# A graph network's first pass: how SyncE fetches 87 pieces of the edge list, and where VectorE computes their first ranks

## The chip, the cores and the metric

The kernel runs on one core of one Trainium2 chip. The metric is the device time of one execution in microseconds (us), and the time of a kernel is the median of its runs. TensorE is called PE in the profile, VectorE DVE, ScalarE ACT, GpSimd POOL and SyncE SP; SPq is SP's own sequencer.

## What is computed

There are 100,000 nodes with 96 numbers each, and 50,000 edges, sorted by their destination. Two graph convolutions with tanh and a normalization are followed by one edge-message layer. The part that matters here is the very first step: each row of `x` is normalized, cut at zero, and written to a table in device memory, from which the first convolution gathers.

```python
h = jnp.maximum(_layernorm(x, axis=-1), 0.0)
x = x + _L0_gnn_ref(h, edge_index, ...)      # two layers: norm-weighted segment sums, tanh, normalization
h = jnp.maximum(_layernorm(x, axis=-1), 0.0)
x = x + _L1_gnn_ref(h, edge_index, edge_attr_96, ...)   # relu(h[src] + edge_attr), segment sum, two projections
```

In the first convolution every row is also scaled by the inverse root of its node's degree, so the degrees have to be known before the first row is written.

## The kernel before

**Tiling.** The nodes are cut into 98 blocks of 1,024 rows: 128 partitions with 8 rows each. A block of `x` is 128 x 768 numbers (384 KB). Its row in `table0` has one column more, so a block that is stored is 128 x 776 numbers (388 KB).

**The stages.** First the degrees are counted (`degrees`, VectorE and TensorE), while ScalarE counts how many edges lie below each of 87 chosen nodes (`counted`). TensorE sums these counts over the partitions (`RANKED`). Then comes the first pass over the 98 blocks, in which TensorE has almost nothing to do: SyncE loads a block, VectorE takes its statistics (`moments`, L901) and, for four blocks at a time, computes scale and shift (`small0`), GpSimd scales four of the eight rows (`spread`, L842), ScalarE the other four and the cut at zero (L1238, L1241), and SyncE stores it (L677). The three layers follow; the first waits until the whole of `table0` is stored.

**The edge list in pieces.** The edges' rows are read once more in 87 pieces, each of 3 to 18 runs of 128 edges. Where a piece begins is its first rank: VectorE computes all 87 in `find_starts` (seven small instructions, L981 to L994) into `starts`. SyncE reads one of them into a register with `value_load` (L672) and starts a transfer from the copy of the edge list in device memory (`edges`) to `edge_got` (L673). When all 87 have landed, VectorE converts them (`take_rows`), TensorE turns them, VectorE checks them against bands of nodes (`take_edges`), and a flag is raised (`raise_flag`) that sends all engines on their way into the layers.

**What sets the order.** All transfers of the first pass stand in SyncE's one program, in order. The first 20 blocks are loaded at once, into the 20 tiles of `x0_f`. After that turn k of the loop does, in this order: the fetches of pieces that belong to this turn, each with its own `value_load`; a wait for `applied` (ScalarE has finished block k); the store of block k; the load of block k + 20 into the tile that became free. Turns 0 to 9 fetch two pieces each, turns 10 to 76 one each, and turns 77 to 97 none. From turn 78 on there is also nothing left to load. The first turn waits for `STARTS`, which VectorE signals in `find_starts`.

**The rings.** ScalarE writes into `rows_f`, three tiles of four blocks. Before it begins a batch of four blocks, it waits until the batch three places back is stored; VectorE, which writes one column of the same tile (L925), waits likewise. VectorE's `small0` of a batch also waits until ScalarE has finished the block ahead of the batch before (`applied`).

**VectorE's side work.** The table `asides` says after which block's statistics VectorE does something else: the roots of the degrees after blocks 1 and 7, `find_starts` after 2, the weights of layer 1 after 16 and 20, `take_rows` after 90, `take_edges` after 93 and `raise_flag` after 96.

Of the kernel before, what the change touches and what calls it, by code (L numbers as in the profile page):

```python
# [227 lines left out]
def gnn_kernel(nc, x, src, dst, edge_attr, w0, b0, g0, be0, w1, b1, g1, be1, mw1, mb1, mw2, mb2, out):  # L228
# [3 lines left out]
    ALU = mybir.AluOpType  # L232
    ACT = mybir.ActivationFunctionType
    AX = mybir.AxisListType
    ds = bass.ds

    N, D = x.shape
    E = src.shape[0]
    P, S = 128, 8
# [11 lines left out]
    COLS = BLOCKS * S  # L251
# [15 lines left out]
    SLOTS, SUPERS, PAIRS, QUAD_N = plan.slots, len(plan.pins), len(plan.pairs), len(plan.quads)  # L267
# [6 lines left out]
    WHOLE = E // P // P * P  # L274
    FULL = E // P
    FIRST_COLS = 16 * S
    LAST_E, APART, EARLY = 2048, 1 << 17, 10
    assert GROUPS4 == 4 and WHOLE == 3 * P and BLOCKS % 2 == 0 and HALF % S == 0 and SUPERS <= 128 and all(plan.pairs_at) and plan.at.index(BLOCKS - 1) >= X_RING + Y_RING

    table_d, table_w = (nc.dram_tensor(n, (PADDED, w), fp32, kind="Internal").ap()  # L280
# [6 lines left out]
    edges = nc.dram_tensor("edges", (2, 4 * P * P), i32, kind="Internal").ap()  # L287
# [47 lines left out]
    with ctx:  # L335
# [19 lines left out]
        lin_in, fast_weights, dst_in, src_in = sem("lin_in"), sem("fast_weights"), sem("dst_in"), sem("src_in")  # L355
# [14 lines left out]
        with fast:  # L370
# [10 lines left out]
            starts = sb("starts", [1, SUPERS], i32)  # L381
# [9 lines left out]
            with early:  # L391
                held.append(early)
                ones = sb("ones", [P, P])
                edge_rows, edge_rowsf = sb("edge_rows", [P, 4, P], i32), sb("edge_rowsf", [P, 4, P])
# [15 lines left out]
                src_edge, next_edge = sb("src_edge", [P, 4, P], i32), sb("next_edge", [P, 4, P], i32)  # L410
# [215 lines left out]
        def prologue_sync(sp):  # L626
# [28 lines left out]
            for i in range(BLOCKS + ring0):  # L655
# [9 lines left out]
                if i >= ring0:  # L665
                    k = i - ring0
                    if k == 0:
                        sp.wait_ge(edges_kept, 16 * 2)
                        sp.wait_ge(dve_part, STARTS)
                    for j in range(2 * k, 2 * k + 2) if k < EARLY else range(k + EARLY, min(k + EARLY + 1, SUPERS)):  # L670
                        t_n, slot = plan.tiles_of[j], plan.slot_of[j]
                        r = sp.value_load(starts[0:1, j:j + 1], min_val=0, max_val=E)  # L672
                        sp.dma_start(edge_got[slot % P:slot % P + t_n, slot // P, :, :],  # L673
                                     edges[:, ds(r, P * t_n)].rearrange("k (t e) -> t k e", e=P)).then_inc(dst_in, 16)
                    sp.wait_ge(applied, k + 1)
                    sp.wait_ge(cols_done, k // 4 + 1)
                    sp.dma_start(rows(table0, plan.at[k]), row_slabs(k, D + 1).rearrange("p s d -> p (s d)")  # L677
                                 ).then_inc(stored[k // 4 % 3], 16)
# [168 lines left out]
        def vector_parts(dve):  # L847
# [130 lines left out]
            def find_starts():  # L978
# [14 lines left out]
                dve.tensor_copy(starts[:, :], held_f[:, :]).then_inc(dve_part, 1)  # L993
                dve.scalar_tensor_tensor(out=same_f[:, :], in0=held_f[:, :], scalar=0.0, in1=start_f[:, :], op0=ALU.add,  # L994
                                         op1=ALU.is_equal, accum_out=same_n[:, :])
                dve.wait_ge(src_in, 16 * 6)
                dve.scalar_tensor_tensor(out=ahead[:, :], in0=edge_rows[:, :, :].rearrange("p g e -> p (g e)"), scalar=0.0,
                                         in1=next_edge[:, :, :].rearrange("p g e -> p (g e)"), op0=ALU.add,
                                         op1=ALU.is_le, accum_out=ahead_n[:, :])

            def gain_w1():
                dve.wait_ge(fast_weights, 16 * 12)
# [5 lines left out]
                dve.tensor_copy(w1a_f[D:D + 2, :], ps[3][0:2, 0, 0:D])  # L1008

            def take_rows():  # L1010
                dve.wait_ge(dst_in, 16 * SUPERS)
                dve.tensor_copy(dst_rowsf[:, :, :], edge_got[:, :, 0, :]).then_inc(dve_part, 1)
                dve.tensor_copy(src_rowsf[:, :, :], edge_got[:, :, 1, :]).then_inc(dve_part, 1)
# [14 lines left out]
            def raise_flag():  # L1028
# [1 line left out]
                dve.tensor_scalar(in_band[:, :], ps[2][0:1, 1, 0:1], float(2 * E + P * COLS + SUPERS + 4 * P * P), None, ALU.is_equal  # L1030
                                  ).then_inc(dve_part, 1)

            asides = {1: lambda: roots(0, FIRST_COLS, 1), 2: find_starts, 7: lambda: roots(FIRST_COLS, COLS, 2),
                      16: gain_w1, 20: take_w1, 90: take_rows, 93: take_edges, 96: raise_flag}

            def first_pass():
                for i in range(BLOCKS):
# [1260 lines left out]
```

## Time and profile before

| what | value |
| --- | --- |
| median of 3 runs | 2480.91 us (2480.69 to 2481.69) |
| the profiled execution | 2492.03 us, span 2490.2 us |
| busy shares of the span | PE 80%, DVE 77%, ACT 81%, POOL 65% |
| granted TensorE clock, mean | 0.900 |
| moved by DMA | 522.43 MB, mean 210 GB/s |
| first pass: first store to first load of layer 0 | 69.3 us to 308.20 us |

The profiled execution took 11.1 us more than the median of the unprofiled runs. The busy shares are means over stages with different limits: the first pass, some 240 us, has hardly any PE work, and the layers from 308 us on have PE at the centre.

### The profile page before, as it was taken

What the parts mean: (1) busy time and instruction counts of PE and PEld (TensorE: products, weight loads), DVE (VectorE), ACT (ScalarE), POOL (GpSimd) and SP (SyncE); (2) the same over time, 40 slices, a digit from 0 to 9 for tenths busy, and PEclk for the clock granted to TensorE, in tenths of its full rate; (3) what the DMA queues carried; (4) which work ended last, traced back from release to release, by engine and by line L of the source; (5) the groups of instructions that cost most, each with busy time, mean ns of one, the idle gap of its engine ahead of it and who ended that gap; (6) DMA issues with size and microseconds to landing.
All of it is one profiled execution on the core that took longest, in us unless ns stands there. A gap on an engine that the chain in (4) does not pass through costs nothing.

```text
span 2490.2 us, 51429 instructions
## 1 busy us (share of the span) xinstructions
PE 1991.7 (80%) x15172; PEld 1829.4 (73%) x15172; DVE 1905.8 (77%) x5423; ACT 2014.7 (81%) x5755; POOL 1626.0 (65%) x3140
## 2 busy tenths in 40 slices
PE   5000089999999986888888988881999999999997
PEld 4000089989999986888878888881888888878876
DVE  8866567877886854899999998976776777676664
ACT  6777758988988945889889797945999999998891
POOL 6876677777777745777765766433776757474450
PEclk9999999989988957999899797955999999998985
DMA  4699878988988925466666565623566656564551
GB/s 170 210 315 315 297 239 306 337 285 300 340 286 283 343 89 204 147 212 213 204 204 214 189 210 168 199 78 126 172 184 181 179 171 178 171 181 142 149 148 52
DMA packets 260579, 522.43 MB, mean 210 GB/s; under 512 B 98195, under 2 KB 101269, under 8 KB 260281
## 3 DMA queue, kind: packets, MB, share of 16 engines
q1 hardware_dynamic: 218057, 452.74, 53.6%
q0 software_dynamic: 42240, 66.32, 10.9%
q8 instruction: 130, 2.13, 0.4%
q14 instruction: 152, 1.25, 0.2%
HBM read 323.16 MB, written 196.52 MB: 209 GB/s over the span
## 4 chain that ended last, share of the span: by engine, by line
PE 46%; DVE 25%; ACT 14%; issue 5%; POOL 4%; DMA 3%; SPq 3%; POOLq 0%; DVEq 0%; ACTq 0%
PE ps L1433 21%; PE ps L1449 6%; PE ps L1468 6%; PE ps L1478 6%; PE ps L1417 6%; DVE hot_ L1085 5%; DVE stat_a_ L901 4%; DVE stat_b_ L901 4%; ACT rows_f_ L1280 3%; DVE rows_f_ L1161 3%; ACT y_f_ L1268 3%; POOL got_f_ L831 2%; DVE y_f_ L1152 2%; ACT rows_f_ L1238 2%; DVE low_f_ L1057 2%
## 5 line engine op out<-in xcount | busy, mean ns | idle before, releaser
L831 POOL DMA_INDIRECT got_f_<-table,src_of x1320 | 1407.2, 1066 | 724.5 <-issue 359.8
L1433 PE MATMUL ps<-hot_,high_f_ 128*98 128x96 f32 (+43 forms) x3648 | 925.2, 294 | 133.3 <-DVE hot_ L1085 131.3
L1433 PE MATMUL ps<-hot_,low_f_ 128*98 128x96 f32 (+43 forms) x3648 | 898.3, 288 | 0.0
L1433 PEld LDWEIGHTS ps<-hot_,high_f_ 128*96 128x96 f32 (+1 forms) x3648 | 679.5, 186 | 175.1 <-DVE low_f_ L1057 74.2
L1433 PEld LDWEIGHTS ps<-hot_,low_f_ 128*96 128x96 f32 (+1 forms) x3648 | 680.7, 187 | 9.0
L1085 DVE TENSOR_SCALAR hot_<-node_at,dst_of 128x544 fp32r<-128x544 f32 (+41 forms) x1380 | 620.3, 480 | 86.3 <-PE ps L1433 85.3
L1268 ACT ACTIVATE y_f_<-ps,ds 128x96 f32<-128x96 f32 x1568 | 405.3, 463 | 73.9 <-PE ps L1449 73.3
L1256 ACT COPY z_f_<-ps 97x1024 f32<-97x1024 f32 (+2 forms) x294 | 317.8, 1081 | 125.3 <-PE ps L1433 124.2
L901 DVE BATCH_NORM_STATS2 stat_a_<-y_f_ 128x6 f32<-128x192 f32 x976 | 306.7, 350 | 6.7 <-ACT y_f_ L1268 6.1
L1289 ACT ACTIVATE y_f_<-y_f_,shift_a_,rstd_a_ 128x96 f32<-128x96 f32 x784 | 295.4, 530 | 0.0
L1334 ACT ACTIVATE x_f_<-in_f_ 128x96 f32<-128x96 f32 x784 | 291.2, 462 | 0.0
L1417 PE MATMUL ps<-ident_f,in_f_ 128*97 128x128 f32 (+1 forms) x1568 | 225.2, 291 | 47.7 <-DMA in_f_<-table 47.7
L1057 DVE TENSOR_TENSOR low_f_<-got_f_,high_f_ 128x396 fp32r<-128x396 f32 (+6 forms) x234 | 125.2, 535 | 168.7 <-ACT high_f_ L1301 168.5
L1280 ACT ACTIVATE rows_f_<-y_f_,scale_a_ 128x96 f32<-128x96 f32 x784 | 238.2, 591 | 0.0
L1478 PEld LDWEIGHTS ps<-mw2a_f,rows_f_ 97*128 97x128 f32 x1568 | 197.2, 197 | 52.6 <-issue 52.6
L1301 ACT CAST high_f_<-got_f_ 128x396 fp32r<-128x396 f32 (+6 forms) x234 | 131.4, 615 | 127.9 <-DMA got_f_<-table,src_of 87.2
L1417 PEld LDWEIGHTS ps<-ident_f,in_f_ 128*97 128x97 f32 (+1 forms) x1568 | 197.6, 180 | 48.0 <-DMA in_f_<-table 48.0
L1449 PE MATMUL ps<-w1a_f,z_f_ 99*128 99x96 f32 x1568 | 221.9, 302 | 0.0
L1449 PE MATMUL ps<-w0a_f,z_f_ 97*128 97x96 f32 x1568 | 209.9, 291 | 0.0
L1449 PEld LDWEIGHTS ps<-w1a_f,z_f_ 99*128 99x128 f32 x1568 | 209.6, 215 | 0.0
L1449 PEld LDWEIGHTS ps<-w0a_f,z_f_ 97*128 97x128 f32 x1568 | 197.8, 205 | 0.0
L1322 ACT ACTIVATE got_f_<-got_f_ 128x96 f32<-128x96 f32 x440 | 166.6, 465 | 36.3 <-DMA got_f_<-table,src_of 36.3
(139 smaller groups left out, 2507.8 us busy)
## 6 DMA issues: line engine op xcount, KB each, us to landing
x_f_<-in_x SPq DMA_DIRECT2D x147, 384.0 KB, 4.6
table<-rows_f_ SPq DMA_DIRECT2D x98, 396.0 KB
in_f_<-table SPq DMA_DIRECT2D x98, 396.0 KB
table<-rows_f_ SPq DMA_DIRECT2D x98, 392.0 KB
in_f_<-table SPq DMA_DIRECT2D x98, 392.0 KB
table<-rows_f_ SPq DMA_DIRECT2D x98, 388.0 KB
in_f_<-table SPq DMA_DIRECT2D x98, 388.0 KB
skip<-x_f_ SPq DMA_DIRECT2D x97, 384.0 KB, 5.0
```

The source lines that it names most:

```text
L831: pool.indirect_dma_start(out=got_f[g][:, u * w:(u + 1) * w], out_offset=None, in_=table[:, :], in_offset=bass.IndirectOffsetOnAxis(ap=src ...
L901: last = dve.bn_stats(st[:, c:c + 2, :].rearrange("p c k -> p (c k)"), tile[:, s:s + 2, :].rearrange("p c d -> p d c"))
L1085: dve.tensor_scalar(hot_view(slot, pw), node_at[:, :, 0:pw], float(first), dst_of[:, c:c + 1], ALU.add, ALU.is_equal).then_inc(hot_ready_f, 1)
L1256: act.copy(z_f[i % 2][0:w, :].rearrange("p (h c) -> p h c", h=2), ps[done % 2][0:w, :, :]).then_inc(evicted, 1)
L1268: last = act.activation(y_f[i % Y_RING][:, s, :], ps[2 + i % 2][:, s // 4, k:k + D], ACT.Tanh, scale=ds2[:, i * S + s, 0:1])
L1280: last = act.activation(to[:, s, 0:D], y[:, s, :], ACT.Copy, scale=scale_a[n % 2][:, c:c + 1])
L1289: last = act.activation(y[:, s, :], y[:, s, :], ACT.Identity, bias=shift_a[n % 2][:, c:c + 1], scale=rstd_a[n % 2][:, c:c + 1])
L1334: last = act.activation(x_f[i % X_RING][:, s, :], own[:, s, 0:D], ACT.Relu, bias=own[:, s, D:D + 1], scale=own[:, s, D + 1:D + 2])
L1417: last = pe.matmul(acc[0:w, s // 4, k:k + P], own[:, s, 0:w], ident_f[:, :], start=s % 4 == 0, stop=False, is_transpose=True, skip_group_c ...
L1433: last = pe.matmul(acc[0:w, h, :].rearrange("m (s p) -> m s p", p=P)[:, :, p0:p0 + pw], part[:, u * wide_w:u * wide_w + w], hot_view(slot, ...
L1449: last = pe.matmul(to[:, s // 4, s % 4 * D:(s % 4 + 1) * D], z_f[i % 2][0:w, s * P:(s + 1) * P], (w0a_f, w1a_f)[layer][:, :], start=True, ...
L1478: last = pe.matmul(ps[3][:, s // 4, s % 4 * D:(s % 4 + 1) * D], hid_f[i % 2][:, s * P:(s + 1) * P], mw2a_f[:, :], start=True, stop=True)
```

## The change

Three things are changed, all in the first pass.

1. SyncE reads the first ranks of eight pieces with one instruction into eight registers, each still with its two bounds instructions, and then starts the transfers of these pieces one by one without a further load. There are 11 such loads where there were 87.
2. The fetches stand elsewhere. Turn 0 fetches 16 pieces ahead of the first store, and the turns after it fetch four pieces in three turns, so that the last piece is fetched in turn 54 and not in turn 76.
3. On VectorE `find_starts` stands after the statistics of block 0, ahead of the first roots. The count `ahead` is taken out of it and moved into `take_rows`. `take_rows`, `take_edges` and `raise_flag` follow blocks 78, 82 and 87, where they followed 90, 93 and 96.

```diff
-    LAST_E, APART, EARLY = 2048, 1 << 17, 10
+    LAST_E, APART, EARLY, AT_ONCE = 2048, 1 << 17, 16, 8
...
-                    for j in range(2 * k, 2 * k + 2) if k < EARLY else range(k + EARLY, min(k + EARLY + 1, SUPERS)):
+                    for j in range(EARLY) if k == 0 else range(EARLY + 4 * (k - 1) // 3, EARLY + 4 * k // 3):
+                        if j >= SUPERS:
+                            continue
+                        if j % AT_ONCE == 0:
+                            _, first_edge = nc.values_load_multi_w_load_instructions(
+                                starts[0:1, j:min(j + AT_ONCE, SUPERS)], engines=(mybir.EngineType.SP,),
+                                min_val=0, max_val=E)
                         t_n, slot = plan.tiles_of[j], plan.slot_of[j]
-                        r = sp.value_load(starts[0:1, j:j + 1], min_val=0, max_val=E)
                         sp.dma_start(edge_got[slot % P:slot % P + t_n, slot // P, :, :],
-                                     edges[:, ds(r, P * t_n)].rearrange("k (t e) -> t k e", e=P)).then_inc(dst_in, 16)
+                                     edges[:, ds(first_edge[j % AT_ONCE], P * t_n)].rearrange("k (t e) -> t k e", e=P)
+                                     ).then_inc(dst_in, 16)
...
             def take_rows():
                 dve.wait_ge(src_in, 16 * 6)
                 dve.scalar_tensor_tensor(out=ahead[:, :], in0=edge_rows[:, :, :].rearrange("p g e -> p (g e)"), scalar=0.0,
                                          in1=next_edge[:, :, :].rearrange("p g e -> p (g e)"), op0=ALU.add,
                                          op1=ALU.is_le, accum_out=ahead_n[:, :])
...
-            asides = {1: lambda: roots(0, FIRST_COLS, 1), 2: find_starts, 7: lambda: roots(FIRST_COLS, COLS, 2),
-                      16: gain_w1, 20: take_w1, 90: take_rows, 93: take_edges, 96: raise_flag}
+            asides = {0: find_starts, 1: lambda: roots(0, FIRST_COLS, 1), 7: lambda: roots(FIRST_COLS, COLS, 2),
+                      16: gain_w1, 20: take_w1, 78: take_rows, 82: take_edges, 87: raise_flag}
```

**SyncE, before:** two turns of the loop after turn 10, each with one fetch (the load of the rank, its two bounds instructions, the address, the transfer), one store and one load of `x`.

```order
L672 TENSOR_LOAD starts
L672 ISA x2
L673 REGISTER_ALU
L673 DMA edge_got<-edges 4x2x128
L677 DMA table<-rows_f_ 128x776
L681 DMA x_f_<-in_x 128x768
```

**SyncE, changed:** the last two of the sixteen fetches of turn 0, its store and load, and turn 1, in which a load of eight ranks stands.

```order
L678 REGISTER_ALU
L678 DMA edge_got<-edges 4x2x128
L678 REGISTER_ALU
L678 DMA edge_got<-edges 4x2x128
L683 DMA table<-rows_f_ 128x776
L687 DMA x_f_<-in_x 128x768
L674 TENSOR_LOAD starts
L674 ISA x16
L678 REGISTER_ALU
L678 DMA edge_got<-edges 6x2x128
L683 DMA table<-rows_f_ 128x776
L687 DMA x_f_<-in_x 128x768
```

Seven of eight fetches have shrunk to the address and the transfer; the eighth brings one TENSOR_LOAD and sixteen bounds instructions.

**VectorE, before:** `find_starts` follows the statistics of block 2 (the names are the ranks on their way to `starts`), with `ahead` at its end.

```order
L975 TENSOR_TENSOR ds<-ds,deg_f 128x128
L901 BN_STATS stat_a_<-x_f_ 128x6 x4
L981 SCALAR_TENSOR_TENSOR rank_f<-ps,rank_of 1x87
L984 SCALAR_TENSOR_TENSOR least_f<-zero_row,rank_f 1x87
L987 TENSOR_TENSOR start_f<-least_f,tiles_behind 1x87
L989 TENSOR_TENSOR held_f<-start_f,start_lo 1x87
L991 TENSOR_TENSOR held_f<-held_f,start_hi 1x87
L993 CAST starts<-held_f 1x87
L994 SCALAR_TENSOR_TENSOR same_f,same_n<-held_f,start_f 1x87
L997 SCALAR_TENSOR_TENSOR ahead,ahead_n<-edge_rows,next_edge 128x512
```

**VectorE, changed:** the same place after the statistics of block 0.

```order
L964 TENSOR_SCALAR deg_f<-ps 128x8 x2
L907 BN_STATS stat_a_<-x_f_ 128x6 x4
L987 SCALAR_TENSOR_TENSOR rank_f<-ps,rank_of 1x87
L990 SCALAR_TENSOR_TENSOR least_f<-zero_row,rank_f 1x87
L993 TENSOR_TENSOR start_f<-least_f,tiles_behind 1x87
L995 TENSOR_TENSOR held_f<-start_f,start_lo 1x87
L997 TENSOR_TENSOR held_f<-held_f,start_hi 1x87
L999 CAST starts<-held_f 1x87
L1000 SCALAR_TENSOR_TENSOR same_f,same_n<-held_f,start_f 1x87
L907 BN_STATS stat_a_<-x_f_ 128x6 x4
L971 RECIPROCAL recip_f<-root_f 128x128
```

The seven instructions have passed the roots and two blocks' statistics, and L997 of before no longer stands among them.

## Rows read from the trace of the kernel before

**Rows 1.** The page, part 4: the chain that ended last, by engine.
```profile
PE 46%; DVE 25%; ACT 14%; issue 5%; POOL 4%; DMA 3%; SPq 3%; POOLq 0%; DVEq 0%; ACTq 0%
```
**Rows 2.** Busy time by stretch: start:end, length, engines, granted clock, DMA share, GB/s.
```profile
20.00:30.00 10.00, 8.96 (x120) 8.49 (x119) 10.00 (x11) 10.00 (x51) 9.21 (x225) 1.00 1.05 393
83.00:107.00 24.00, 0.48 (x2) 0.09 (x2) 21.26 (x103) 23.90 (x62) 24.00 (x171) 1.00 0.67 217
107.00:277.00 170.00, 0.00 (x0) 0.00 (x0) 99.74 (x495) 126.11 (x336) 123.12 (x550) 1.00 0.93 311
277.00:290.00 13.00, 2.44 (x16) 1.87 (x16) 12.46 (x51) 10.02 (x28) 5.22 (x13) 1.00 1.01 372
560.00:600.00 40.00, 39.95 (x349) 38.84 (x347) 31.42 (x95) 40.00 (x139) 31.34 (x29) 1.00 0.98 335
310.00:890.00 580.00, 548.83 (x4558) 536.77 (x4559) 447.79 (x1323) 500.54 (x1680) 451.45 (x422) 0.93 0.87 297
```
**Rows 3.** Timeline of SyncE: start, duration, queue, line, operation, transfer, count.
```profile
134.84 0.31 SPq L673 DMA_DIRECT2D edge_got<-edges  x1
135.25 0.33 SPq L677 DMA_DIRECT2D table<-rows_f_  x1
135.62 0.42 SPq L681 DMA_DIRECT2D x_f_<-in_x  x1
137.16 0.31 SPq L673 DMA_DIRECT2D edge_got<-edges  x1
```
**Rows 4.** SyncE's lines: duration ns min/median/max, first and last start us.
```profile
L672 SPq TENSOR_LOAD <-starts x87: 461/768/1567, 60.8 to 273.8; - x87
...
L673 SPq DMA_DIRECT2D edge_got<-edges x87: 303/311/411, 61.8 to 275.0; - x87
...
L677 SPq DMA_DIRECT2D table<-rows_f_ x98: 319/327/1231, 69.3 to 305.9; - x98
...
L681 SPq DMA_DIRECT2D x_f_<-in_x x50: 422/432/1057, 9.8 to 258.1; - x50
```
**Rows 5.** The chain of waits between 53 and 320 us, by line.
```profile
by line: ACT rows_f_ L1238 17.2%; SPq L672 13.4%; DMA table<-rows_f_ 12.2%; issue 7.0%; SPq L681 5.9%; DVE stat_a_ L901 5.7%; POOL y_f_ L842 5.6%; ACT rows_f_ L1241 5.1%; SPq L673 5.0%; POOL x_f_ L842 4.3%; SPq L677 4.1%; POOL got_f_ L831 2
```
**Rows 6.** Who waited for whom, 53 to 310 us: in total, times, longest.
```profile
DVE rows_f_ L925 <- DMA table<-rows_f_: 66.6, 17, 5.4
...
ACT rows_f_ L1238 <- DMA table<-rows_f_: 43.5, 16, 3.8
```
**Rows 7.** Timeline of VectorE around the ranks: start, duration, line, operation.
```profile
53.63 2.19 DVE L901 BATCH_NORM_STATS2 stat_a_<-x_f_ 128x6 f32<-128x192 f32 x8
...
59.08 0.22 DVE L981 SCALAR_TENSOR_TENSOR rank_f<-ps,rank_of 1x87 f32<-1x87 f32 x1
...
60.50 0.19 DVE L993 CAST starts<-held_f 1x87 int32<-1x87 f32 x1
...
60.79 0.68 DVE L997 SCALAR_TENSOR_TENSOR ahead<-edge_rows,next_edge 128x512 f32<-128x512 int32 x1
```
**Rows 8.** Timeline of ScalarE: blocks 5 and 6, and two blocks near the end.
```profile
83.19 1.53 ACT L1238 ACTIVATE rows_f_<-x_f_,shift_a_,scale_a_ 128x96 f32<-128x96 f32 x4
...
85.15 1.53 ACT L1238 ACTIVATE rows_f_<-x_f_,shift_a_,scale_a_ 128x96 f32<-128x96 f32 x4
...
289.15 1.52 ACT L1238 ACTIVATE rows_f_<-x_f_,shift_a_,scale_a_ 128x96 f32<-128x96 f32 x4
...
291.00 1.53 ACT L1238 ACTIVATE rows_f_<-y_f_,shift_a_,scale_a_ 128x96 f32<-128x96 f32 x4
```
**Rows 9.** The end of the first pass, SyncE and ScalarE.
```profile
277.38 28.80 SPq L677 DMA_DIRECT2D table<-rows_f_  x20
308.20 0.80 SPq L694 DMA_DIRECT2D in_f_<-table  x2
...
305.33 0.51 ACT L1241 ACTIVATE rows_f_<-y_f_ 128x384 f32<-128x384 f32 x1
```

More of the change, by code:

```diff
@@ L995, in find_starts @@
                                          op1=ALU.is_equal, accum_out=same_n[:, :])
[L996 to L999, printed above, removed]
             def gain_w1():
@@ L1010, in take_rows @@
             def take_rows():
+                dve.wait_ge(src_in, 16 * 6)
+                dve.scalar_tensor_tensor(out=ahead[:, :], in0=edge_rows[:, :, :].rearrange("p g e -> p (g e)"), scalar=0.0,
+                                         in1=next_edge[:, :, :].rearrange("p g e -> p (g e)"), op0=ALU.add,
+                                         op1=ALU.is_le, accum_out=ahead_n[:, :])
                 dve.wait_ge(dst_in, 16 * SUPERS)
```

## The prediction

> **What bounds the kernel now.** The page's chain comes first: PE holds 46% of it and SyncE's queue only 3% [rows 1]. That is a mean over 2490 us. The change touches only the first pass, so the next view is the chain cut to 53 to 320 us [rows 5]: there SyncE's rank load L672 alone has 13.4%, and L673, L677 and L681 another 15%. SyncE is most of the chain's own issue work, and the stores that it issues (12.2%) are what the others wait for. The waits say it from the other side: DVE waited 66.6 us and ACT 43.5 us for stores to land [rows 6], and those stores went out late because SyncE came to them late.
>
> Then one turn of SyncE [rows 3]. From the fetch at 134.84 to the next at 137.16 are 2.32 us: the transfer instructions take 0.31 + 0.33 + 0.42 us, and from the end of the load (136.04) to the next fetch 1.12 us pass with nothing but the rank's load, its bounds and its address. The rank load has a median of 0.77 us and goes up to 1.57 [rows 4]. No wait stands in this turn. A block that is stored and one that is loaded are 128 x 776 x 4 + 128 x 768 x 4 = 397,312 + 393,216 = 790,528 bytes; at the 311 GB/s of 107 to 277 us [rows 2] that is 2.54 us per turn, about SyncE's turn with its longer loads. ScalarE needs less: 85.15 - 83.19 = 1.96 us per block early, while GpSimd also sets its bands, and 291.00 - 289.15 = 1.85 us later [rows 8]. So from 83 to 277 us the first pass runs at SyncE's pace.
>
> Last, what is close behind. The DMA share in that stretch is 0.93 [rows 2]. A store and a load mixed one to one move 311 GB/s at a share of 0.93, which is 334 at 1.00. Loads alone moved 393 GB/s at 1.05, and the stretch that is nearly all stores 372 at 1.01. In layer 0, also mixed, it was 335 at 0.98. **The DMA engines are the next bound, some 8% away, and not ScalarE.**
>
> **The change, part by part.**
>
> *Rank loads.* 87 loads become 11, the bounds instructions stay 174. A fetch costs 1.12 + 0.31 = 1.43 us now and some 0.1 + 0.31 = 0.4 us without its load (the gap between the fetch and the store behind it, 0.10 us, is what the small steps take [rows 3]). A load of eight has no row. From below it costs what a single one does, 0.77 us, and its 16 bounds instructions what is left of the gap eight times, 8 x (1.12 - 0.77) = 2.8 us at most; from above it is eight whole single ones, 8 x 1.12 = 9.0 us. I take 3 us, near the lower end, because it is one TENSOR_LOAD. SyncE's work from turn 1 to turn 77 is then 71 x 0.4 + 9 x 3 + 77 x 0.86 (a store and a load with their gaps) = 28 + 27 + 66 = 121 us in a stretch that took over 200. SyncE is no longer the bound; even with 9.0 us for each load it is 175 us.
>
> *Sixteen fetches ahead of the first store.* `find_starts` now begins after block 0's statistics: 53.63 + 2.19 / 2 = 54.7 us, and needs 60.69 - 59.08 = 1.6 us [rows 7], so the ranks are there at 56.3 and not at 60.7. SyncE then spends 2 x 3 + 16 x 0.4 = 12.4 us, until 68.7. The first store went out at 69.3 [rows 4], when ScalarE had its block; with `ahead` (0.6 us) out of VectorE's path it can go at 68.7. So these fetches cost nothing, by a hair; with loads of 9 us the first store goes at 80.7. They also lie where the DMA engines stand still.
>
> *VectorE's moved side work.* `take_rows` after block 78 needs the piece of turn 54, fetched some 20 blocks earlier, and TensorE is idle. Its work is some 4 us of small instructions, which fall where VectorE waited for stores [rows 6]. Cost nothing; without that cover, 4 us. The flag is still raised before the last block, so no engine enters layer 0 later for it.
>
> *The new pace.* Before, block 4 was finished at 83.19 [rows 8]; now at 82.6. From there ScalarE asks for a store and a load every 1.96 us, 403 GB/s, which the DMA engines did not give in any mixed stretch. I take 340 GB/s for the mix: the bounds are 334 (share 1.00) and 351 (share 1.05, which loads alone reached), and layer 0's 335 at 0.98 makes 342 at 1.00. A pair takes 790,528 / 340,000 = 2.325 us. Blocks 4 to 77 are 74 pairs, 172.0 us, so the last load and store 77 are through at 254.6. ScalarE is held by its ring of twelve blocks from about block 54 on: batch 22 (blocks 88 to 91) begins when stores up to 79 have landed, two stores of 397 KB at 372 GB/s later (2.1 us), plus some 2 us until a store's landing is known: 258.7. Ten blocks are left, 10 x 1.85 = 18.5 us: 277.2. After ScalarE's last instruction (305.33 + 0.51 = 305.84) it took 2.36 us until layer 0's first load at 308.20 [rows 9], now the same: 279.6. **The first pass ends 308.2 - 279.6 = 28.6 us earlier.** With 334 GB/s it is 26, with 351 it is 34. The layers behind it have the same instructions and start 28.6 us earlier as a whole.
>
> The sum is made in the profiled execution, with 28 us, rounded down for small stalls: 2492.0 - 28 = 2464 us. The median of the runs lies 11.1 us lower, and the first pass has no PE work in it that a clock could stretch, so I take the same 28 us from it: 2480.9 - 28 = 2453 us.
>
> **The rivals.**
>
> *The DMA engines are at their limit already.* For: a share of 0.93, and loads and stores that alternate may never reach 1.00. Against: 0.98 was reached in layer 0, and 1.01 right behind the stretch. Then a pair takes 2.54 us, 74 take 188, the last load is through at 270.6, and the end is 295.6: 12.6 us are won, all of them ahead of 107 us, where SyncE did turns with two fetches at a DMA share of 0.67. 2468 us.
>
> *A ceiling of memory for reads and writes together.* If the packets' times overlap more in a full queue, the mix could go faster than its share says, up to 358 GB/s: a pair in 2.21 us, the last load at 246, the end at 271, 37 us won, 2444 us. The page "DMA: Bandwidth & Descriptors" of the Trainium skill (section "Where 436 GB/s comes from") puts the limit of transfers between device memory and on-chip memory at about 358 GB/s for a core. This case's trace shows 393 GB/s for loads alone, so that figure is no hard ceiling here.
>
> *ScalarE becomes the bound.* If the mix could do 403 GB/s: 82.6 + 40 x 1.96 + 53 x 1.85 + 2.4 = 261.5, 47 us won, 2434 us. Against it stands every mixed row.
>
> *The load of eight costs eight loads.* The first store at 80.7, later turns at SyncE's 175 us: the DMA engines start 12 us late at full pace, of which ScalarE's pause until 82.6 hides most; some 10 us less are won, 2463 us.
>
> *Slower: a full queue makes the mix slower.* Now the engines have slack between transfers. With some 20 transfers of 0.39 MB queued, reads and writes may disturb each other more than at 0.93. For: at a share of 0.67 the mix made 217 / 0.67 = 324 per full share, at 0.93 it made 334, so nothing shows the trend; against: just that. The end stays at 308.2 if the last load is through at 283, a pair in 2.71 us, 292 GB/s. Below that the kernel is slower; at 275 GB/s a pair takes 2.87 us and the end is 320, 2493 us.
>
> *Given back in the layers.* Layer 0 had a granted clock of 0.93 with PE busy 549 of 580 us [rows 2]. PE now rests 28 us less before it. If the clock fell by a twentieth of that for it, the 28 us would be gone: 2481 us. No row ties the clock to the time PE rested before.
>
> **How the numbers follow.** Forecast (340 GB/s, 334 to 351) 0.60; DMA at its limit 0.15; 358 GB/s 0.08; ScalarE the bound 0.04; dear loads of eight 0.05; given back 0.04; slower 0.04. A measurement of this kernel can tell about 0.2%, 5 us, from no change. Faster by more than that are the first five, 0.92; the same 0.04; slower 0.04. The range reaches from the 358 GB/s case to the DMA limit, 2443 to 2469; outside are some 0.15.
>
> **What would show it.** The first rank load near 56 us and the first store near 69. SyncE's turns with gaps that are waits for ScalarE, not rank loads. DMA share at or near 1.00 and 340 GB/s from 83 to 255 us. The landing of `x` loads far longer than now, as the queue fills. ScalarE in no wait until about block 54, then for stores. Layer 0's first load near 280 us, and layers of the same length. The prediction is wrong if the share stays at 0.93 with 311 GB/s, if the gap in SyncE's turn doesn't shrink, or if layer 0 grows.

## The result, and the profile after

| | before | after |
|---|---|---|
| median of the runs, us | 2480.8 (2474.3 to 2481.7, 4 runs) | 2449.55 (2445.1 to 2454.2, 4 runs) |
| profiled execution, us | 2492.0 | 2450.9 |
| its span, us | 2490.2 | 2449.1 |
| mean granted clock | 0.900 | 0.917 |
| layer 0's first load starts, us | 308.20 | 279.62 |
| from there to the end of the span, us | 2182.0 | 2169.5 |

After is 0.988 of before, with a 95% interval of 0.9854 to 0.9905: 31 us, between 24 and 36. The two profiled executions lie 41 us apart. 28.6 us of that are the first pass; the other 12.5 us lie in the layers, whose instructions are the same. In the twelve profiled executions of this study the layers took from 2155.4 to 2182.0 us, whatever had been changed ahead of them, so I judge all kernels by the end of the first pass, the start of layer 0's first load, and by the medians. The end of the first pass is read from one profiled execution of each kernel.

**The whole.** Span, and the page's chain by engine, of after; the part of SyncE's queue went from 3% to 1% [rows 1].

```profile
span 2449.1 us, 51353 instructions
...
PE 43%; DVE 27%; ACT 14%; POOL 6%; issue 5%; DMA 3%; SPq 1%; POOLq 0%; DVEq 0%; ACTq 0%
```

**The end of the first pass.** SyncE's timeline of after, columns as in rows 3, answers to [rows 9].

```profile
242.96 34.64 SPq L683 DMA_DIRECT2D table<-rows_f_  x20
279.62 0.80 SPq L700 DMA_DIRECT2D in_f_<-table  x2
```

The last twenty stores begin at 242.96 and not at 277.38: up to the last load of `x` the pass is 34.4 us shorter. But these twenty take 34.64 us and not 28.80: ScalarE ends at 277.26, at 1.85 us a block [rows 8] it still has some 18 blocks before it, where it had 15 in the kernel before. So 5.8 us go back. 34.4 - 5.8 = 28.6 us. The stores of SyncE's timeline show where the 34.4 us arise: store 10 goes 9.8 us earlier than before, store 55 17.1 us earlier, and the other 17.3 us are won in the 23 turns behind it, in which nothing is fetched any more.

**The stretches.** The windows of after, columns as in [rows 2].

```profile
20.00:30.00 10.00, 8.94 (x119) 8.46 (x119) 9.99 (x11) 10.00 (x51) 8.97 (x217) 1.00 1.04 382
...
83.00:107.00 24.00, 0.48 (x2) 0.09 (x2) 21.26 (x102) 23.89 (x63) 24.00 (x170) 1.00 0.83 300
107.00:150.00 43.00, 0.00 (x0) 0.00 (x0) 32.94 (x161) 41.55 (x107) 43.00 (x296) 1.00 0.91 334
150.00:200.00 50.00, 0.00 (x0) 0.00 (x0) 30.71 (x151) 40.10 (x107) 39.66 (x152) 1.00 0.87 319
200.00:220.00 20.00, 0.00 (x0) 0.00 (x0) 14.25 (x70) 17.10 (x46) 14.56 (x36) 1.00 1.03 404
220.00:240.00 20.00, 2.44 (x16) 1.87 (x16) 17.84 (x73) 17.68 (x48) 15.98 (x35) 1.00 1.03 404
...
83.00:255.00 172.00, 2.92 (x18) 1.95 (x18) 131.82 (x624) 154.36 (x405) 150.24 (x717) 1.00 0.93 347
...
280.00:860.00 580.00, 545.67 (x4585) 533.32 (x4586) 449.03 (x1324) 500.01 (x1680) 452.24 (x420) 0.96 0.88 297
```

There is not one pace but two. While SyncE still fetches pieces, until about 200 us, the mixture moves 319 to 334 GB/s at a share of 0.87 to 0.91, hardly more than before. Then, with nothing but stores and loads left, it moves **404 GB/s**, where I had taken 340 as the most. Layer 0 is as it was (297 GB/s; PE busy 546 of 580 us against 549).

Inside the slow part the rate is not even. Here are the GB/s of after from 164 to 194 us in 40 slices of 0.75 us:

```profile
GB/s 177 49 39 385 227 299 399 314 373 407 404 416 409 406 408 389 402 419 395 266 25 8 323 260 180 400 397 426 399 400 417 396 337 403 415 398 408 415 353 57
```

Most slices have some 400 GB/s, and about every 14 us the engines run dry, here at 165, 179.5 and 193.5 us: each time at the end of a stop that SyncE makes for a load of eight ranks (164.94, 179.37 and 194.04 us in the turns below), until its next store is under way. So 319 to 334 GB/s were no limit of the DMA engines. They ran at some 400 and stopped in between.

Until 150 us ScalarE did not feel this. It was busy 41.55 of the 43 us from 107 to 150, because its ring let it run up to twelve blocks ahead of the stores.

**SyncE's turns.** The last turns of one period of after (six turns, eight fetches, one load of eight), and a piece of the stretch without fetches, answer to [rows 3].

```profile
172.84 1.31 SPq L678 DMA_DIRECT2D edge_got<-edges  x2
174.25 0.35 SPq L683 DMA_DIRECT2D table<-rows_f_  x1
174.65 0.49 SPq L687 DMA_DIRECT2D x_f_<-in_x  x1
179.37 0.33 SPq L678 DMA_DIRECT2D edge_got<-edges  x1
179.80 0.34 SPq L683 DMA_DIRECT2D table<-rows_f_  x1
180.18 0.43 SPq L687 DMA_DIRECT2D x_f_<-in_x  x1
180.78 0.31 SPq L678 DMA_DIRECT2D edge_got<-edges  x1
...
207.68 1.10 SPq L683 DMA_DIRECT2D table<-rows_f_  x1
208.82 0.79 SPq L687 DMA_DIRECT2D y_f_<-in_x  x1
209.71 1.02 SPq L683 DMA_DIRECT2D table<-rows_f_  x1
```

From the end of the load at 175.14 to the fetch at 179.37 are 4.2 us in which SyncE does the rank load and its sixteen bounds instructions and nothing else. The next turn is short, 179.37 to 180.78 = 1.41 us. The fetches right behind such a gap start at 106.50, 120.69, 135.77, 150.27, 164.94, 179.37 and 194.04: 87.5 us for 36 turns, 2.43 us a turn. One turn of before with one fetch took 2.32 [rows 3], and 2.53 in the mean of 107 to 277 us. Behind the last fetch a turn is 1.68 us in the mean (23 turns from 204.27 to 242.96; the one shown takes 2.03): SyncE catches up with ScalarE and issues faster than the engines move. Its issues there take from 0.45 to 1.55 us, 0.79 at the median, where they took 0.33 at the median before.

**SyncE's load line** of after, as in [rows 4].

```profile
L674 SPq FUSED_REGOPS  x87: 147/147/186, 57.2 to 193.7; - x87
L674 SPq SEQ_ASSERT  x87: 18/18/37, 57.4 to 193.8; - x87
L674 SPq TENSOR_LOAD <-starts x11: 732/1826/2297, 56.4 to 189.8; - x11
```

FUSED_REGOPS and SEQ_ASSERT are the two bounds instructions, once for each rank. The load of eight is 1.83 us at the median against 0.77 for a single one, and its bounds instructions are busy 8 x (0.147 + 0.018) = 1.3 us. 1.8 + 1.3 = 3.1; the gap of 4.2 holds 1.1 us more in which the profile shows nothing on SyncE.

**Who still waited.** Waits of after, 53 to 290 us (total, times, longest), answer to [rows 6]; behind them one wait on ScalarE's timeline.

```profile
DVE rows_f_ L931 <- DMA table<-rows_f_: 28.7, 11, 4.5
...
ACT rows_f_ L1244 <- DMA table<-rows_f_: 13.8, 10, 3.0
```

```profile
163.23 1.54 ACT L1244 ACTIVATE rows_f_<-x_f_,shift_a_,scale_a_ 128x96 f32<-128x96 f32 x4 [2.35 <-DMA table<-rows_f_]
```

The waits for stores fell from 66.6 to 28.7 and from 43.5 to 13.8 us. ScalarE's first is at 153.38 and the last at 234.05; the bigger of them (2.35 us here, 3.00 at 202.15) come about once a period.

### The profile page after: what moved, and what is told of

Its sections match the earlier page's. It is cut to its first block, busy times and chain, and to the rows that moved or that the text cites. A ratio compares the mean times of both kernels' runs of the same rounds, so it can differ in the third digit from the quotient of the medians.

```text
span 2449.1 us, 51353 instructions
## 1 busy us (share of the span) xinstructions
PE 1959.5 (80%) x15172; PEld 1794.5 (73%) x15172; DVE 1909.1 (78%) x5423; ACT 2016.2 (82%) x5755; POOL 1632.8 (67%) x3140
## 4 chain that ended last, share of the span: by engine, by line
PE 43%; DVE 27%; ACT 14%; POOL 6%; issue 5%; DMA 3%; SPq 1%; POOLq 0%; DVEq 0%; ACTq 0%
PE ps L1439 19%; PE ps L1474 6%; PE ps L1484 6%; DVE hot_ L1091 6%; PE ps L1423 5%; PE ps L1455 5%; DVE stat_a_ L907 4%; ACT rows_f_ L1286 4%; DVE stat_b_ L907 4%; POOL got_f_ L837 3%; DVE rows_f_ L1167 3%; ACT y_f_ L1274 3%; DVE y_f_ L1158 2%; DVE low_f_ L1063 2%; DMA got_f_<-table,src_of 2%
## 5 line engine op out<-in xcount | busy, mean ns | idle before, releaser
L1439 PE MATMUL ps<-hot_,high_f_ 128*98 128x96 f32 (+43 forms) x3648 | 907.3, 290 | 152.4 <-DVE hot_ L1091 150.0
L1439 PE MATMUL ps<-hot_,low_f_ 128*98 128x96 f32 (+43 forms) x3648 | 881.0, 285 | 0.0
L1439 PEld LDWEIGHTS ps<-hot_,high_f_ 128*96 128x96 f32 (+1 forms) x3648 | 664.2, 182 | 197.2 <-DVE low_f_ L1063 86.5
L1439 PEld LDWEIGHTS ps<-hot_,low_f_ 128*96 128x96 f32 (+1 forms) x3648 | 665.9, 183 | 8.7
L1423 PE MATMUL ps<-ident_f,in_f_ 128*97 128x128 f32 (+1 forms) x1568 | 219.1, 286 | 67.7 <-DMA in_f_<-table 67.7
L1423 PEld LDWEIGHTS ps<-ident_f,in_f_ 128*97 128x97 f32 (+1 forms) x1568 | 191.8, 176 | 68.0 <-DMA in_f_<-table 68.0
L1455 PE MATMUL ps<-w1a_f,z_f_ 99*128 99x96 f32 x1568 | 212.6, 293 | 0.0
L1455 PEld LDWEIGHTS ps<-w1a_f,z_f_ 99*128 99x128 f32 x1568 | 200.6, 207 | 0.0
L1484 PE MATMUL ps<-mw2a_f,rows_f_ 97*128 97x96 f32 x1568 | 196.8, 281 | 1.1 <-DVE y_f_ L1198 1.1
```

What stands on the lines that cost most here:

```text
L1423: last = pe.matmul(acc[0:w, s // 4, k:k + P], own[:, s, 0:w], ident_f[:, :], start=s % 4 == 0, stop=False, is_transpose=True, skip_group_c ...
L1439: last = pe.matmul(acc[0:w, h, :].rearrange("m (s p) -> m s p", p=P)[:, :, p0:p0 + pw], part[:, u * wide_w:u * wide_w + w], hot_view(slot, ...
L1455: last = pe.matmul(to[:, s // 4, s % 4 * D:(s % 4 + 1) * D], z_f[i % 2][0:w, s * P:(s + 1) * P], (w0a_f, w1a_f)[layer][:, :], start=True, ...
L1484: last = pe.matmul(ps[3][:, s // 4, s % 4 * D:(s % 4 + 1) * D], hid_f[i % 2][:, s * P:(s + 1) * P], mw2a_f[:, :], start=True, stop=True)
```

## The experiments

Three questions were open: which part gives the 28.6 us, what still holds the pass back while SyncE fetches, and where the DMA engines' real limit lies. Every kernel was compared with the kernel before on the same chip.

**The loads of eight alone.** The kernel before, with its old turns.

```diff
-    LAST_E, APART, EARLY = 2048, 1 << 17, 10
+    LAST_E, APART, EARLY, AT_ONCE = 2048, 1 << 17, 10, 8
...
-                        r = sp.value_load(starts[0:1, j:j + 1], min_val=0, max_val=E)
+                        if j % AT_ONCE == 0:
+                            _, first_edge = nc.values_load_multi_w_load_instructions(...)
```

> The kernel before with one part of the change alone: the ranks are loaded eight at a time, while the fetches stand in their old turns (two each in turns 0 to 9, then one) and VectorE's side work in its old places. In the changed kernel's trace a turn of SyncE without a rank load takes 1.4 us and a load of eight 3.5 to 4.5 us with its bounds. Theory A (after the result: SyncE's issue was the bound, and the DMA engines can move a store and a load mixed at about 400 GB/s, as 404 GB/s between 200 and 240 us of the changed kernel suggests): with one fetch per turn SyncE needs 1.4 + 4/8 = 1.9 us per turn, about ScalarE's 1.85 to 1.96, so the whole stretch runs at ScalarE's pace and layer 0's first load comes at 262 to 270 us, earlier than the 279.6 of the full change. Theory B (the prediction: the mix is limited to about 340 GB/s): 2.33 us per pair, layer 0's first load at 278 to 284 us.

Layer 0's first load came at 282.77, median 2456.0, ratio 0.9916 (0.9885 to 0.9947). SyncE's timeline shows the gap of the loads of eight again:

```profile
176.49 0.46 SPq L685 DMA_DIRECT2D x_f_<-in_x  x1
181.55 0.32 SPq L676 DMA_DIRECT2D edge_got<-edges  x1
...
282.77 0.80 SPq L698 DMA_DIRECT2D in_f_<-table  x2
```

```profile
110.00:200.00 90.00, 0.00 (x0) 0.00 (x0) 65.56 (x319) 83.85 (x219) 83.77 (x441) 1.00 0.95 354
```

The end lies outside theory A's range and inside theory B's, but not for B's reason: even with the gaps in it, the window of this run above has 354 GB/s, more than the 340 that B takes for the limit. What A had too small is SyncE's turn. The gap is 4.6 us here, and the turns between the gaps take 1.7 us and not 1.4, which makes 2.30 us a turn (163.16 to 181.55 for eight of them) where A had 1.9. Alone, this part gives 25.4 us; the other two parts, added to it, give the 3.2 us up to 28.6.

**The new turns alone.** The changed kernel with the old single loads.

```diff
-                        if j % AT_ONCE == 0:
-                            _, first_edge = nc.values_load_multi_w_load_instructions(...)
+                        r = sp.value_load(starts[0:1, j:j + 1], min_val=0, max_val=E)
```

> The changed kernel with one load and one pair of bounds for each rank again, everything else kept: sixteen fetches ahead of the first store, then four in three turns, VectorE's side work in its new places. A fetch costs SyncE 1.43 us, so turns 1 to 54 take 0.86 + 1.33 x 1.43 = 2.8 us each, and turn 54 is reached at about 80 + 54 x 2.8 = 230 us. Theory A (SyncE the bound, DMA mix about 400 GB/s): from there the pairs go at 1.96 us or less, ScalarE's own pace sets the end, layer 0's first load at 286 to 294 us. Theory B (340 GB/s): 23 more pairs at 2.33 us, then 18 stores and ScalarE's rest, 304 to 310 us.

314.31: the first pass is 6.1 us *longer* than before, outside both expectations, and the ratio 1.0028 (0.9994 to 1.0062) is no difference that a measurement of this kernel can tell. Windows and SyncE's timeline of this run:

```profile
100.00:140.00 40.00, 0.00 (x0) 0.00 (x0) 22.67 (x110) 29.76 (x79) 35.56 (x252) 1.00 0.82 267
...
260.00:280.00 20.00, 2.44 (x16) 1.87 (x16) 18.41 (x79) 16.64 (x45) 15.51 (x33) 1.00 1.03 405
```

```profile
277.70 34.58 SPq L680 DMA_DIRECT2D table<-rows_f_  x20
314.31 0.80 SPq L697 DMA_DIRECT2D in_f_<-table  x2
```

With a dear fetch the placement does three things. Sixteen fetches hold the first store until 77.47; four fetches in three turns slow the turns to some 3 us (267 GB/s); and when the fetches are over and 405 GB/s flow, ScalarE has nearly all of the last twenty blocks still to compute, so that their stores take 34.58 us as in the changed kernel. What is saved at turns 55 to 77 was already spent ahead of them. So the new turns cost 6.1 us with single loads and are worth at most 3.2 us with loads of eight: the parts do not simply add up.

**VectorE's part alone** (`find_starts` after block 0, `ahead` in `take_rows`), on the kernel before.

```diff
...
-            asides = {1: lambda: roots(0, FIRST_COLS, 1), 2: find_starts, 7: lambda: roots(FIRST_COLS, COLS, 2),
+            asides = {0: find_starts, 1: lambda: roots(0, FIRST_COLS, 1), 7: lambda: roots(FIRST_COLS, COLS, 2),
```

> The kernel before with VectorE's part of the change alone: the ranks after block 0's statistics, the count ahead in the later step; rank loads, fetches and the three later steps (blocks 90, 93, 96) as before. Both theories: the first rank load at 56.4 us instead of 60.8 and the first store at about 68.7 instead of 69.3; SyncE has done turn 0's two fetches long before. The turns after it are SyncE's as before, so layer 0's first load comes 0 to 1 us earlier, at 307 to 308.5 us, and the time of the whole kernel is the same within 0.2%. If the early ranks were worth more than that, SyncE would not be the bound between 70 and 277 us.

307.94, ratio 1.0018 (0.9991 to 1.0046); the first store went at 68.69 and not at 69.31. It is worth 0.3 us of the first pass, as expected, and no time that can be measured.

**No rank read at all.** The changed kernel, each fetch with its rank as a constant.

```diff
-                                     edges[:, ds(first_edge[j % AT_ONCE], P * t_n)].rearrange("k (t e) -> t k e", e=P)
+                                     edges[:, ds(FIRSTS[j], P * t_n)].rearrange("k (t e) -> t k e", e=P)
```

> The changed kernel with no rank load at all: the 87 first ranks stand as constants in the program, so the reading of the ranks into SyncE's registers and their bounds are left out; every transfer is the same. SyncE's turn then takes at most 1.6 us. Theory A (SyncE is still the bound of the changed kernel up to turn 54, because a load of eight stops it for 4 us): ScalarE's 1.85 to 1.96 us per block or the DMA engines at 400 GB/s set the pace, DMA share 1.00 or more at about 400 GB/s from 110 us on, layer 0's first load at 261 to 268 us, 12 to 18 us ahead of the changed kernel. Theory B (DMA engines the bound at 340 GB/s): layer 0's first load stays within 3 us of 279.6.

263.68, median 2434.3, ratio 0.983 (0.9769 to 0.989). Window of this run, 110 to 200 us, and the same window of after below it:

```profile
110.00:200.00 90.00, 0.00 (x0) 0.00 (x0) 70.58 (x344) 88.51 (x233) 88.88 (x448) 1.00 1.03 399
```

```profile
110.00:200.00 90.00, 0.00 (x0) 0.00 (x0) 60.69 (x297) 78.92 (x206) 79.66 (x427) 1.00 0.89 330
```

This settles it. With the fetches' transfers all in place but the reading of ranks gone, the mixture flows at 399 GB/s, ScalarE is busy 88.5 of 90 us, and in this window it waits for no store. In the changed kernel, as long as it fetches pieces, **SyncE is still what holds the pass back, and the DMA engines are not.** Reading the ranks costs the changed kernel another 15.9 us. The end lies near the 261.5 that my rival "ScalarE the bound" had worked out. The DMA engines are close behind ScalarE, though. In the changed kernel from 205 to 240 us, with no fetches left and 404 GB/s, ScalarE still waited four times for stores, 1.9 us in all: its later pace of 1.85 us a block would ask for 427 GB/s.

**The load or its bounds instructions?** The changed kernel, loads of eight kept, bounds instructions left out.

```diff
-                                min_val=0, max_val=E)
+                                min_val=0, max_val=E,
+                                skip_runtime_bounds_check_because="find_starts holds every rank between 0 and E")
```

> The changed kernel without the sixteen bounds instructions behind each load of eight ranks (the bounds checks are left out; the results stay the same). In the changed kernel SyncE stands still for some 4.1 us at each load of eight between 83 and 200 us, of which the load itself takes 1.8. Theory A1 (the rest is the bounds instructions): the gap falls to about 2 us, six turns with eight fetches from 14.6 to 12.4 us, close to ScalarE's 11.8, and layer 0's first load comes at 264 to 270 us instead of 279.6. Theory A2 (the gap is the load and its start-up behind a DMA issue, the bounds run beside other work): the gap stays above 3.5 us and layer 0's first load at 276 us or later.

263.49, just ahead of theory A1's range, median 2434.9, ratio 0.9825 (0.9793 to 0.9856). Window and load line of this run:

```profile
110.00:200.00 90.00, 0.00 (x0) 0.00 (x0) 70.65 (x345) 88.49 (x234) 88.96 (x444) 1.00 1.01 386
```

```profile
L674 SPq TENSOR_LOAD <-starts x11: 733/1667/2039, 56.4 to 175.5; - x11
```

The load of eight itself, 1.67 us every six turns, costs nothing any more: the pass runs at ScalarE's pace. Leaving out the bounds instructions alone gives at least 16.1 us for 87 ranks, 0.19 us each; at least, because ScalarE is the bound behind them. The gap at a load of eight shows their whole price: it fell from 4.1 to 2.0 us at the median (behind 95 us), 2.1 us for eight ranks or some 0.27 us each. They can be left out here only because `find_starts` already holds each rank between two bounds before it writes `starts`.

**The same on the kernel before**, single loads, old turns (here the load through the other call, with `AT_ONCE` of 1).

> The kernel before with its 87 single rank loads in their old turns, but without the two bounds instructions behind each (the bounds checks are left out; the results stay the same). Theory (the bounds cost SyncE about 0.27 us a rank, as the gap at a load of eight suggests: 4.1 - 1.8 - 0.1 = 2.2 us for eight): a turn with one fetch falls from 2.52 to 2.25 us, over some 77 turns 21 us, layer 0's first load at 285 to 290 us instead of 308. Rival (the prediction's reading: a rank's cost is mostly its load, and the bounds are small): layer 0's first load at 302 us or later. Rival 2 (a single load still leaves the DMA engines and ScalarE waiting half of the time, but the bounds are half of the cost and more): below 280.

290.30, median 2460.8, ratio 0.9933 (0.9897 to 0.9969). One turn of its SyncE, and its window:

```profile
129.73 0.31 SPq L677 DMA_DIRECT2D edge_got<-edges  x1
...
131.92 0.31 SPq L677 DMA_DIRECT2D edge_got<-edges  x1
```

```profile
110.00:200.00 90.00, 0.00 (x0) 0.00 (x0) 62.36 (x299) 79.16 (x208) 78.07 (x430) 1.00 0.97 338
```

The end came just behind the expected 285 to 290 us. 17.9 us of the first pass for 87 ranks are 0.21 us each, where the trace shows 0.165 us of busy time for a rank's bounds; a turn fell from 2.53 to 2.34 us in the mean. So this small edit to the old kernel, with the loads single and nothing moved, gives about two thirds of what the whole change gives.

**How many ranks at once?** The changed kernel with groups of four, and of sixteen.

```diff
-    LAST_E, APART, EARLY, AT_ONCE = 2048, 1 << 17, 16, 8
+    LAST_E, APART, EARLY, AT_ONCE = 2048, 1 << 17, 16, 4
```

> The changed kernel with four ranks per load and not eight: 22 loads, each with eight bounds instructions, the rest kept. Theory S (only SyncE's total matters): the gap per load is about 0.1 + 1.2 + 1.1 = 2.4 us, twice as often, three turns with four fetches in 4.6 + 2.4 = 7.0 us where they took 7.3, layer 0's first load at 273 to 278 us. Theory Q (a gap costs only what the transfers in flight, some 4 us of them, do not cover): gaps of 2.4 us are covered, the DMA share from 110 to 200 us rises from 0.89 to about 1.0, and ScalarE's pace sets the end, 263 to 269 us.

> The changed kernel with sixteen ranks per load: 6 loads, each with 32 bounds instructions. The gap is some 3 + 4.4 = 7.5 us every twelve turns. Theory S (only the total matters): twelve turns in 18.6 + 7.5 = 26.1 us where they took 29.2, layer 0's first load at 270 to 276 us. Theory Q (the part of a gap that is not covered by transfers in flight is lost): about 4 us of 7.5 are lost where twice about 1.5 were, the DMA share falls, layer 0's first load at 280 to 286 us. The sixteen fetches of turn 0 need one load instead of two.

| ranks at once | TENSOR_LOAD, median us | gap, median us | layer 0's first load |
|---|---|---|---|
| 4 | 1.10 | 2.38 | 278.81 |
| 8 (after) | 1.83 | 4.09 | 279.62 |
| 16 | 2.25 | 6.55 | 273.87 |

The gaps are those behind 95 us that read a full group.

The lines of the load with four and with sixteen ranks at once:

```profile
L674 SPq TENSOR_LOAD <-starts x22: 502/1101/1938, 56.5 to 196.4; - x22
```

```profile
L674 SPq TENSOR_LOAD <-starts x6: 1177/2246/2414, 56.4 to 183.9; - x6
```

A rank costs 0.60 us of gap with four at once, 0.51 with eight and 0.41 with sixteen. Four end within a microsecond of eight, behind the ranges of both theories. Theory Q had the short gaps covered by the transfers in flight, but from 110 to 200 us the share was 0.94 and the rate 332 GB/s, so they are not. Why four are no worse than eight, with more gap in all, was not tried. Sixteen win 5.8 us, inside theory S's range. That a long stop is worse than two short ones was the rival, and it fell: ScalarE waited 8.2 us for stores in all, where it waited 13.8 in the changed kernel. Medians: four 2457.4, ratio 0.991 (0.9878 to 0.9943); sixteen was run once, 2445.6.

**One fetch a turn** behind the sixteen, in place of four in three turns.

```diff
-                    for j in range(EARLY) if k == 0 else range(EARLY + 4 * (k - 1) // 3, EARLY + 4 * k // 3):
+                    for j in range(EARLY) if k == 0 else range(EARLY + k - 1, EARLY + k):
...
-                      16: gain_w1, 20: take_w1, 78: take_rows, 82: take_edges, 87: raise_flag}
+                      16: gain_w1, 20: take_w1, 86: take_rows, 90: take_edges, 94: raise_flag}
```

> The changed kernel with loads of eight and their bounds, but after turn 0 one fetch per turn up to turn 71 instead of four in three turns up to turn 54; take_rows, take_edges and raise_flag after blocks 86, 90 and 94. It asks whether it matters for the time where the same SyncE work stands. Theory T (SyncE's work is lost wherever it stands while its turns are the bound, and ScalarE needs 1.85 us per block in any case): eight turns take 18.3 us as in the run with eight at once alone, 2.29 us against 2.43 now, but for 71 turns instead of 54; from turn 71 on only ScalarE's 26 blocks are left; layer 0's first load 278 to 284 us, within 4 us of the changed kernel's 279.6. Rival (early fetches hurt, spread ones are hidden in ScalarE's slack): 268 to 274 us.

279.05, median 2447.4, ratio 0.9891 (0.9845 to 0.9936): the changed kernel's time. SyncE's work is the same sum, spread over 71 turns and not 54. Four fetches in three turns or one in a turn makes no difference that shows.

**Several of these together:** the changed kernel with four at once, no bounds instructions, one fetch a turn.

> A version that should beat both kernels: four ranks per load, no bounds instructions (left out), sixteen fetches ahead of the first store and then one per turn, take_rows, take_edges and raise_flag after blocks 86, 90 and 94. SyncE needs 1.4 us per turn plus about 1.3 us every four turns, 1.75 us, less than ScalarE's 1.85 to 1.96. All theories in which SyncE's issue is the bound: SyncE waits for ScalarE in most turns, layer 0's first load at 262 to 267 us, about as with constants (263.7), and the whole kernel 12 to 17 us faster than the changed one. If a single load still stops SyncE for 4 us, 275 us or later.

263.54, median 2434.7, ratio 0.9814 (0.9777 to 0.985), at 401 GB/s and ScalarE busy 88.5 of 90 us. It is no better than the kernel with loads of eight and no bounds instructions. Three quite different kernels end within 0.2 us of each other (263.49, 263.54, 263.68), each with ScalarE busy 88.5 of the 90 us and in no wait for a store: that is ScalarE's floor for this pass, some 16 us under the changed kernel, and their medians (2434.3 to 2434.9) lie some 15 us under its median.

## Why the prediction was right, and where it was not

2453 us were predicted and 2449.55 measured; layer 0's first load was predicted at 279.6 and came at 279.62. That agreement is luck: two steps failed, in opposite directions.

- **SyncE bounds the first pass.** Right. Each kernel that took work from SyncE had a shorter pass; VectorE's part, which took none, moved it by 0.3 us.
- **"The DMA engines are the next bound, some 8% away, and not ScalarE."** Failed. The 334 of the range came from dividing the rate by the share, 311 / 0.93. The mixture moved 404 GB/s at 1.03 in the changed kernel's own stretch from 200 to 240 us, and 399 at 1.03 over 90 us without rank reads. A pair in a free stretch takes 790,528 / 404,000 = 1.96 us, ScalarE's own early pace, and not 2.325; the engines and ScalarE lie side by side, some 30% from where the kernel was. "Against it stands every mixed row" was written of the rival that had this right, at a chance of 0.04. Every mixed row had been taken while SyncE's turn set the rate, so none of them could show a limit.
- **A load of eight at 3 us, and "SyncE is no longer the bound".** Failed, though the size wasn't far off. The first one, ahead of all stores, takes 56.4 to 59.41 = 3.0 us; under traffic they take 3.5 to 4.5. What failed is the conclusion: I spread 121 us of work over 77 turns and compared it with a DMA limit that wasn't there. In the fetching turns there are eight fetches in six: 6 x 0.86 + 8 x 0.4 + 3 = 11.4 us by my prices, 1.9 us a turn, already level with the 1.96 us that ScalarE asks. Measured are 14.6: 4.2 for the load of eight; 6 x 0.98 for stores and loads; 8 x 0.42 for fetches; and some 1 us, most of it in fetches that take longer (0.52 us for one, 1.31 for a pair). So SyncE's turns had gaps that were rank loads, and not waits for ScalarE as the prediction wanted to see.
- **How the errors cancel.** Predicted were 340 GB/s from 83 to 255 us at a share near 1.00. Measured in this window are 347 GB/s at a share of 0.93, but no part of it looked like that: some 323 GB/s until 204 us, below all that the range allowed, and 404 behind it, above all of it. Only the mean of the two is right, and with it the last load: predicted through at 254.6, it was issued at 241.94 and landed 13.3 us later, at 255.2. ScalarE's ten blocks behind 258.7 us came as predicted: it ended at 277.26, predicted 277.2. With the true pair time alone, and SyncE's stops still left out, the sum would have ended at the rival's 261.5 us, 18 us too early.
- **Ranks ready at 56.3, sixteen fetches by 68.7, "by a hair".** The rank load started at 56.4. The fetches took until 69.97, 13.6 us and not 12.4, and the first store went at 70.08, 0.8 us later than before: a small cost where I had put none. The timeline of after:

```profile
59.41 10.56 SPq L678 DMA_DIRECT2D edge_got<-edges  x16
70.08 0.37 SPq L683 DMA_DIRECT2D table<-rows_f_  x1
```

- **VectorE's moved work costs nothing.** Right: 0.3 us won by the part alone.
- **ScalarE in no wait until about block 54.** Wrong: it waits for stores from 153.38 on, about block 36, and no longer after 234.
- **The landing of `x` loads far longer.** Only in part. The median from issue to landing was 4.2 us before, 4.7 to 5.2 between 120 and 200 us and 9.2 between 204 and 243. With no ranks read at all it is 5.7 to 6.9.
- **The rival of 358 GB/s** gave 2444 us, and the page "DMA: Bandwidth & Descriptors" of the Trainium skill (section "Where 436 GB/s comes from") was its source. 404 GB/s of stores and loads mixed are above it, as 393 and 382 GB/s of loads alone are. In this kernel, which runs on one core, it is no ceiling.
- **Given back in the layers; slower by a full queue.** Neither. Layer 0's clock was 0.96 where it had been 0.93, and the fullest queue moved the most bytes.
- **28 us from the median.** 31, between 24 and 36. The 28.6 us of the first pass account for it; the further 12.5 us of the profiled spans are the layers' own scatter.

## What to carry over

Before you call a second resource the next bound, look for a stretch in which it is the one that limits: a share of 0.93 and a rate of 311 GB/s, taken while the issuing engine set the pace, told nothing of where the limit lies. Write out the turn of the engine that issues the transfers, each address register with its load and its bounds instructions, and compare it period by period with the pace of its consumer, not as a sum over the whole stage. And price the cheapest edit by itself: leaving the bounds instructions out gave 17.9 us on the old kernel with nothing moved, and what was moved here gave at most 3.2. A forecast whose total is right can still be wrong in each of its stretches, so check the stretches.

## What was not expected of the hardware

- **The DMA share is not proportional to the rate.** The mixture moved 313 GB/s at 0.93 (before, 110 to 200 us) and 399 to 404 at 1.03: 28% more for a share that is 11% larger. At the same share of 0.93 and in the same window the kernel with sixteen ranks at once, in which the engines alternate between full rate and nothing, moved 351:

```profile
110.00:200.00 90.00, 0.00 (x0) 0.00 (x0) 64.41 (x313) 82.55 (x216) 82.81 (x430) 1.00 0.93 351
```

- **Stores and loads mixed are as fast as loads alone.** 404 GB/s against 382 to 393.
- **Bounds instructions cost more than their busy time.** For a rank 0.19 to 0.21 us of the first pass, and some 0.27 us of SyncE's gap, with 0.165 us busy.
- **A register load takes longer the more ranks it reads, but far from in proportion, and longer at some times than at others.** 0.77 us for one, 1.10 for four, 1.83 for eight and 2.25 for sixteen, at the median. A load of eight takes from 0.73 to 2.30 us in one kernel; that the traffic is what lengthens it is my guess and was not tried.
- **The queue slows its issuer.** In the 404 GB/s stretch SyncE's issues take 0.79 us at the median where they took 0.33, and landings get no longer than 13.3 us. That it is the full queue that holds SyncE back is my reading of the two together; no run varied its depth.
